# Vision tower on one core: routing tensors in PSUM, one-piece conv split, and ScalarE copies into PSUM as inputs of VectorE

**Profile.** One profiled execution on the slowest core, in us unless ns is written; L12 is line 12 of the kernel. 1 busy time (PEld: TensorE's weight loads), 2 busy tenths in 40 slices (PEclk: granted clock), 3 DMA queues, 4 the chain that ended last, 5 costly groups with the idle time before them and its releaser, 6 DMA issues.

```text
span 897.7 us, 10675 instructions
## 1 busy us (share of the span) xinstructions
PE 580.1 (65%) x2794; PEld 309.8 (35%) x2794; DVE 700.1 (78%) x1015; ACT 479.1 (53%) x719; POOL 655.5 (73%) x547
## 2 busy tenths in 40 slices
PE   2345313486957595559776795769575955695487
PEld 2122101233533353225532462335333532253245
DVE  6526997598899878997899888988899788887133
ACT  3496575565466556746567556654675562432121
POOL 0108679876997699878988698869976998789112
PEclk9655655577976798788957796679757985599589
DMA  9131232113521262225322253233212422141021
GB/s 345 57 107 77 78 141 71 55 58 120 188 88 54 79 216 72 89 78 188 117 88 78 95 175 89 76 119 118 82 47 78 158 71 88 70 162 57 0 72 41
DMA packets 42897, 90.67 MB, mean 101 GB/s; under 512 B 5568, under 2 KB 28480, under 8 KB 41568
## 3 DMA queue, kind: packets, MB, share of 16 engines
q1 hardware_dynamic: 42848, 90.18, 30.1%
HBM read 85.57 MB, written 3.54 MB: 99 GB/s over the span
## 4 chain that ended last, share of the span: by engine, by line
DVE 26%; issue 25%; PE 19%; POOL 17%; ACT 6%; DMA 3%; SPq 2%; DVEq 1%; POOLq 1%; ACTq 0%
POOL hc L1529 7%; PE pf L707 6%; POOL work L1549 5%; PE pf L528 4%; POOL ya L1538 3%; DVE pb L1164 3%; PE pg L528 2%; DVE stats L1088 2%; DVE hs L1172 2%; PE pf L565 2%; DVE pb L1167 2%; DVE pf L1105 1%; SPq L456 1%; PE pf L644 1%; PE pf L643 1%
## 5 line engine op out<-in xcount | busy, mean ns | idle before, releaser
L1529 POOL TENSOR_TENSOR hc<-hs,cg 128x512 f32<-128x512 f32 x192 | 254.2, 1324 | 129.8 <-DVE hs L1172 126.5
L1172 DVE TENSOR_TENSOR_SCAN hs<-decay,pb 128x512 f32<-128x512 f32 x192 | 234.4, 1221 | 44.3 <-ACT decay L927 15.4
L1538 POOL TENSOR_TENSOR ya<-ya,hc 128x512 f32<-128x512 f32 x192 | 250.7, 1306 | 15.5 <-POOL hc L1529 0.7
L626 PE MATMUL pb<-bc,sel 96*128 96x512 bf16 x128 | 64.0, 500 | 136.4 <-DVE hs L1172 131.8
L707 PE MATMUL pf<-w,work 128*128 128x192 f32 x576 | 119.7, 355 | 17.1 <-POOL work L1549 14.2
L707 PEld LDWEIGHTS pf<-w,work 128*128 128x128 f32 x576 | 101.3, 203 | 40.7 <-POOL work L1549 31.8
L1549 POOL TENSOR_TENSOR work<-work,cwg 128x512 f32<-128x512 f32 x64 | 81.2, 1270 | 35.3 <-DMA cwg<-cw_home 18.4
L927 ACT ACTIVATE decay<-dt,a_neg 128x504 f32<-128x504 f32 x128 | 89.4, 704 | 23.7 <-DVE hs L1172 14.1
L1164 DVE TENSOR_TENSOR pb<-pb,ut 128x512 f32<-128x512 f32 x128 | 87.7, 685 | 8.9 <-PE pb L626 6.1
L819 ACT ACTIVATE xn<-h,shift,rstd 128x192 f32<-128x192 f32 x68 | 31.7, 536 | 76.7 <-POOL shift L1506 76.7
L528 PE MATMUL pf<-x_parts,w_hi 128*128 128x512 f16 x240 | 71.7, 411 | 0.2 <-DVE work L1258 0.2
(11 more groups left out here) (194 smaller groups left out, 1131.8 us busy)
## 6 DMA issues: line engine op xcount, KB each, us to landing
cg<-c_home SPq DMA_DIRECT2D x64, 512.0 KB, 3.7
cg<-c_home SPq DMA_DIRECT2D x128, 128.0 KB, 3.9
cwg<-cw_home SPq DMA_DIRECT2D x32, 512.0 KB, 4.3
xs<-in_x_dram SPq DMA_DIRECT2D x8, 1536.0 KB, 7.4
out_dram<-h SPq DMA_DIRECT2D x8, 384.0 KB, 2.7
work<-in_w_dram SPq DMA_DIRECT2D x2, 1152.0 KB, 11.8
w<-in_w_dram SPq DMA_DIRECT2D x1, 864.0 KB, 14.6
cg<-in_in_w_dram SPq DMA_DIRECT2D x1, 704.0 KB, 7.9
```

Source lines behind the costliest of these rows:

```text
L626: last = mm(dst[:], sel[:, n, :], bc[par][:, :], start=True, stop=True)
L1172: v.tensor_tensor_scan(hs[u % H_RING], decay[u % A_RING], b[:], 0.0, ALU.mult, ALU.add).then_inc(s_h_ready, 1)
L1529: g.tensor_tensor(hc[u % Y_RING], hs[u % H_RING], cg[slot][:, j, :], ALU.mult).then_inc(s_hc_ready, 1)
L1538: g.tensor_tensor(dst, dst, hc[u % Y_RING], ALU.add).then_inc(s_y_added, 1)
```

**Timings so far.**

| what | value |
|---|---|
| median of 3 runs | 899.13 us (897.78 to 900.15) |
| the profiled execution's own time | 899.52 us |
| its span, first to last instruction | 897.7 us |
| DVE busy | 700.1 us (78%) |
| POOL busy | 655.5 us (73%) |
| PE busy, PEld busy | 580.1 us (65%), 309.8 us (35%) |
| ACT busy | 479.1 us (53%) |
| granted TensorE clock, mean | 0.753 |

**Reference program.**

```python
h = tok(x)                      # quantised patch embedding: 768 -> 192
h = h + mixer(layernorm(h))     # state-space mixer
h = h + ffn(layernorm(h))       # 8 experts, top 2, and a shared one
# mixer
x_in, z = split(x @ in_w.T + in_b)
x_conv = silu(conv3(x_in) + conv_b)
delta = softplus(x_conv @ delta_w.T + delta_b)
B, C = x_conv @ B_proj_w.T, x_conv @ C_proj_w.T     # 16 states
h_t = exp(delta_t * A) * h_(t-1) + delta_t * B_t * x_t ;  y_t = sum_n h_t C_t
out = ((y + x_conv * D_param) * silu(z)) @ out_w.T + out_b
# ffn, per token
s = sigmoid(x @ gate_w.T) + gate_bias
# 4 groups of 2 experts: keep the 2 groups with the largest sums,
# of the 4 experts left keep 2; weights = scores / (their sum + 1e-6)
y = sum_e w_e * (silu(x @ w1_e) * (x @ w3_e)) @ w2_e + shared expert
```

**Patch.** Four things are done. (1) The group sums, leads, ranks, the masked scores and the inverse of the weights' sum move from SBUF tiles into columns of `G[1]`; where an instruction needs two copies of the same tensor, one is in SBUF and one in PSUM, so the group sums and the masked scores are each computed twice. (2) `xc_high` and `xc_low` work on 768 columns in one instruction each. (3) ACT copies `xc` into `zh` in slot 21 (`xc_copy`), and `step_inputs` reads it there. (4) ACT copies `zs` into `zh` in slot 23 (`zs_copy`) and a quarter of `ya` into the free half of `G[1]` in slot 0 (`y1_copy`); `mixer_out` reads both there and makes part A of `yg` first.

```diff
-              delta_evac=8, ..., shift_x=(13, 14), relu=18, abs=19,
+              delta_evac=8, ..., shift_x=(13, 14), y1_copy=0, xc_copy=21, zs_copy=23, relu=18, abs=19,
...
+        gsum_p, g_rank, g_out, masked_p, e_rank = (
+            G[1][:, first:first + TT * n].rearrange("p (t e) -> p t e", e=n)
+            for first, n in ((32, 4), (112, 4), (128, 4), (144, E), (432, E)))
+        g_lead = G[1][:, 48:112].rearrange("p (t a b) -> p t a b", a=4, b=4)
+        e_lead = G[1][:, 176:432].rearrange("p (t a b) -> p t a b", a=8, b=8)
+        winv = G[1][:, 464:464 + TT]
...
-                for part, src in enumerate((rest_hi, rest_lo)):
+                for part, src in enumerate((xc_hi, xc_lo)):
...
-                        sp.dma_start(xc_rest[part * DR:(part + 1) * DR, toks], src[rows, :]).then_inc(s_xc_rest, 16)
+                        sp.dma_start(xc_rest[part * DR:(part + 1) * DR, toks], src[rows, B]).then_inc(s_xc_rest, 16)
...
             def in_z(c):
+                wait(pe, s_ut_ready, c)
...
-                f(xc_hi[:], xc[par][:, A], ACT.Copy, scale=in_scale[:, 1:2])
-                f(rest_hi[:], xc[par][:, B], ACT.Copy, scale=in_scale[:, 1:2]).then_inc(s_xc_hi, 1)
+                f(xc_hi[:], xc[par][:], ACT.Copy, scale=in_scale[:, 1:2]).then_inc(s_xc_hi, 1)
...
+            def xc_copy(c, par, post):
+                act.wait_ge(s_zs_ready, c + 1)
+                if post:
+                    act.wait_ge(s_eg_ready, (c - 1) * EX)
+                f(zh, xc[par][:], ACT.Copy).then_inc(s_xc_copied, 1)
+
+            def zs_copy(c, par, post, pre):
+                if post:
+                    act.wait_ge(s_eg_ready, c * EX)
+                if pre:
+                    act.wait_ge(s_ut_ready, c + 2)
+                f(zh, zs[par][:], ACT.Copy).then_inc(s_zs_copied, 1)
+
+            def y1_copy(c, par):
+                act.wait_ge(s_y_added, (c + 1) * NU)
+                f(G[1][:, HALF:2 * HALF], ya[par][:, CH + HALF:], ACT.Copy).then_inc(s_y1_copied, 1)
...
-                v.scalar_tensor_tensor(xc_lo[:], xc[par][:, A], in_scale[:, 1:2], xc_hi[:], ALU.mult, ALU.subtract)
-                v.scalar_tensor_tensor(rest_lo[:], xc[par][:, B], in_scale[:, 1:2], rest_hi[:], ALU.mult,
+                v.scalar_tensor_tensor(xc_lo[:], xc[par][:], in_scale[:, 1:2], xc_hi[:], ALU.mult,
                                        ALU.subtract).then_inc(s_xc_lo, 1)
...
-                v.tensor_tensor(ut[par][:], dt[par][:], xc[par][:], ALU.mult).then_inc(s_ut_ready, 1)
+                dve.wait_ge(s_xc_copied, c + 1)
+                v.tensor_tensor(ut[par][:], dt[par][:], zh, ALU.mult).then_inc(s_ut_ready, 1)
...
-                v.tensor_tensor(yb[:], ya[par][:, CH:CH + HALF], ya[par][:, CH + HALF:], ALU.add)\
-                    .then_inc(s_yb_ready, 1)
-                v.tensor_tensor(yg[:, A], ya[par][:, A], zs[par][:, A], ALU.mult).then_inc(s_yg_ready, 1)
+                dve.wait_ge(s_zs_copied, c + 1)
+                v.tensor_tensor(yg[:, A], ya[par][:, A], zh[:, A], ALU.mult).then_inc(s_yg_ready, 1)
+                dve.wait_ge(s_y1_copied, c + 1)
+                v.tensor_tensor(yb[:], ya[par][:, CH:CH + HALF], G[1][:, HALF:2 * HALF], ALU.add).then_inc(s_yb_ready, 1)
                 dve.wait_ge(s_yb_ready, c + 1)
-                v.tensor_tensor(yg[:, B], yb[:], zs[par][:, B], ALU.mult).then_inc(s_yg_ready, 1)
+                v.tensor_tensor(yg[:, B], yb[:], zh[:, B], ALU.mult).then_inc(s_yg_ready, 1)
...
-                v.tensor_tensor(gsum[:], pairs[:, :, :, 0], pairs[:, :, :, 1], ALU.add).then_inc(s_gsum_ready, 1)
+                v.tensor_reduce(gsum[:], pairs, AX.X, ALU.add)
+                v.tensor_reduce(gsum_p, pairs, AX.X, ALU.add).then_inc(s_gsum_ready, 1)
...
-                lead(g_lead, gsum[:], 4).then_inc(s_glead_ready, 1)
+                lead(g_lead, gsum_p, gsum[:], 4).then_inc(s_glead_ready, 1)
...
-                v.tensor_tensor(masked[:].rearrange("p t (g j) -> p t g j", j=2),
-                                biased[:].rearrange("p t (g j) -> p t g j", j=2),
-                                g_out[:].unsqueeze(3).broadcast_to([P, TT, 4, 2]), ALU.add).then_inc(s_masked_ready, 1)
+                for dst in (masked[:], masked_p):
+                    last = v.tensor_tensor(dst.rearrange("p t (g j) -> p t g j", j=2),
+                                           biased[:].rearrange("p t (g j) -> p t g j", j=2),
+                                           g_out.unsqueeze(3).broadcast_to([P, TT, 4, 2]), ALU.add)
+                last.then_inc(s_masked_ready, 1)
...
-                lead(e_lead, masked[:], 8).then_inc(s_elead_ready, 1)
+                lead(e_lead, masked_p, masked[:], 8).then_inc(s_elead_ready, 1)
```

More of the change, by code:

```diff
@@ L75 @@
 ACT_AT = dict(copy1=0, x_evac=2, conv_tanh=3, scale_x=(0, 1), xc_high=4, z_evac=5, norm_apply2=5, copy2=7, gate_tanh=8, scores=9,
-              delta_evac=8, bc_high=7, bc_mid=8, y_init=11, cw_rows=11, lift_x=(11, 12), shift_x=(13, 14), relu=18, abs=19,
+              delta_evac=8, bc_high=7, bc_mid=8, y_init=11, cw_rows=11, lift_x=(11, 12), shift_x=(13, 14), y1_copy=0, xc_copy=21, zs_copy=23, relu=18, abs=19,
               exp=20, ln=20, norm_apply1=22)
@@ L159, in build @@
         xc = [sb(f"xc{i}", [P, PK]) for i in range(2)]
-        xc_hi, xc_lo, xc_rest = (sb(name, [P, CH], F16) for name in ("xc_hi", "xc_lo", "xc_rest"))
-        rest_hi, rest_lo = (sb(name, [P, HALF], F16) for name in ("rest_hi", "rest_lo"))
+        xc_hi, xc_lo = (sb(name, [P, PK], F16) for name in ("xc_hi", "xc_lo"))
+        xc_rest = sb("xc_rest", [P, CH], F16)
         zs = [sb(f"zs{i}", [P, PK]) for i in range(2)]
@@ L190, in build @@
         gsum = sb("gsum", [P, TT, 4])
-        g_lead = sb("g_lead", [P, TT, 4, 4])
-        g_rank = sb("g_rank", [P, TT, 4])
-        g_out = sb("g_out", [P, TT, 4])
         masked = sb("masked", [P, TT, E])
-        e_lead = sb("e_lead", [P, TT, 8, 8])
-        e_rank = sb("e_rank", [P, TT, E])
         e_w = sb("e_w", [P, TT, E + 1])
         wsum = sb("wsum", [P, TT])
-        winv = sb("winv", [P, TT])
         cw = sb("cw", [P, TT, 32])
@@ L297, in build @@
         s_ut_ready = sem("ut_ready")
+        s_xc_copied = sem("xc_copied")
+        s_zs_copied = sem("zs_copied")
+        s_y1_copied = sem("y1_copied")
         s_bc_hi = sem("bc_hi")
@@ L960, in misc @@
                     x_evac(i + 1)
+                if post and slot == ACT_AT["y1_copy"]:
+                    y1_copy(i - 1, 1 - par)
+                if pre and slot == ACT_AT["xc_copy"]:
+                    xc_copy(i + 1, 1 - par, post)
+                if slot == ACT_AT["zs_copy"]:
+                    zs_copy(i, par, post, pre)
                 if pre and slot == ACT_AT["conv_tanh"]:
@@ L1044, in _ @@
                 softplus(0, step)
+            xc_copy(0, 0, False)
             shift_x(1, 0)
@@ L1052, in _ @@
             c = n_chunks - 1
+            y1_copy(c, 1)
             norm_apply(c, 1, h1)
@@ L1191, in residual, with lead @@
                 last.then_inc(s_h1_ready, 1)
-            def lead(dst, values, n):
-                other = values.unsqueeze(2).broadcast_to([P, TT, n, n])
+            def lead(dst, values_p, values, n):
+                other = values_p.unsqueeze(2).broadcast_to([P, TT, n, n])
                 own = values.unsqueeze(3).broadcast_to([P, TT, n, n])
-                return v.tensor_tensor(dst[:], other, own, ALU.subtract)
+                return v.tensor_tensor(dst, other, own, ALU.subtract)
             def beats(dst, tie, n):
                 floor = tie[:].rearrange("p (a b) -> p a b", a=n).unsqueeze(1).broadcast_to([P, TT, n, n])
-                return v.tensor_tensor(dst[:], dst[:], floor, ALU.is_gt)
+                return v.tensor_tensor(dst, dst, floor, ALU.is_gt)
             def route_groups(c):
```

**Predicted.** DVE was taken to bound the stretch ahead of the expert loop, POOL the loop. Savings of 28.3 + 8.0 + 9.3 + 2.8 = 48.4 us, less 1.0 added, took 899.5 to 852; forecast's own range 845 to 859, full range 841 to 868.

**Outcome.** Run time went down by 5.5%.

The changed kernel takes 849.14 us (median of 4 runs, 847.5 to 850.39); the kernel before, run beside it, 898.45 (897.47 to 900.15). The ratio is 0.9445, 95% interval 0.9429 to 0.9461: 49.3 us less. The profiled execution took 849.76 us, span 848.0, mean granted clock 0.790.

The account below looks back on a forecast made before the run.

Parts of the forecast that it names:

- Routing, 3.4 + 0.64 a body: Routing block ahead of the expert loop, bodies 1 to 7: 3.4 us saved, plus cw's lost wait of 0.64; 28.3 us.
- xc_low, 1.15: Merged split ahead of the routing: one 768-column instruction instead of two saves 1.15 us in bodies 0 to 6, 8.0 us.
- The convolution, 1.85: Convolution start in bodies 2 to 6: 1.85 us earlier, not DVE's full 3.9; 9.3 us in all.
- The cap by `x_evac`: Ahead of the convolution: DVE would idle up to 2 us until ACT's x_evac, limiting the gain to 1.85 us.
- ACT's added work: xc_copy, zs_copy and y1_copy on ACT: 2.1 us a body, nothing on the path while ACT's gaps stand.
- the net of 0.1: x_evac on ACT: moved up 0.6 us through POOL's norm_low, delayed 0.49 by y1_copy; net 0.1 us.
- Body 7 and the tail, 6.3: Last body: 2.8 us at the mixer output and 3.4 + 0.64 at the routing; tail loses 0.4 and 0.1.
- Body 1: First steady-type body: routing 3.4 + 0.64 and xc_low 1.15 saved; nothing at the convolution, where DVE already waited for x_evac.
- PSUM operands, nothing taken, 8 us kept for the range: Sixteen instructions a body with PSUM operands: no cost assumed; upper bound 1.1 us a body; costlier-operand rival 860, chance 0.1.
- ACT and PE do eat part of the first half: Rival: copies and output projection come late ahead of the routing, losing the 9.3 and 8.0 us; 869, chance 0.2.
- DVE's whole saving carries: Rival at the convolution: x_evac moves too because PE's clock rises, 5 x 2 us more saved; 842, chance 0.12.
- The slower rival: Rival in the expert loop: PE loses its clock, at 1.2 GHz the loop lasts 67 us; 1060, chance 0.02.

Follow-up runs that it names:

- g_out_sbuf: The changed kernel with g_out alone back in SBUF, so its instruction reads PSUM and writes SBUF; 859.81 us, ratio 0.9564.
- the parts run alone: Three runs, each the kernel before with one part: routing in PSUM 872.97 us, ACT's three copies 883.56, xc_high and xc_low in one instruction each 895.1.
- route_only: The kernel before with only the routing's tensors moved to PSUM, no ACT copies, split still in two; 872.97 us, ratio 0.9719.
- ut_undone: The changed kernel with the step inputs (ut) reading xc from SBUF again and without xc_copy; 858.17 us, ratio 0.9552.
- warm_both: The changed kernel with unused PE matmuls added, 9 ahead of the delta matmuls and 16 ahead of the first expert's down-projection; 847.54 us, ratio 0.9436.

**Why the prediction was right, and by which steps it wasn't.**

Predicted 852 with 845 to 859 as the forecast's own range; measured 849.14. The mechanism, instructions that end their wait with POOL's and lose it when an operand is in PSUM, is shown by `g_out_sbuf` and by the parts run alone. That the sizes fit so closely is in part luck. The terms give a steady body 3.4 + 0.64 + 1.15 + 1.85 = 7.04 us and it lost 7.05, but in body 4 the convolution gave 0.64 more than predicted and `bc` took 0.63 back.

- *What waits for POOL.* Shown: the same small instruction with an SBUF source and an SBUF result has a median of 1420 ns, with a PSUM source and an SBUF result 174. Not every instruction with SBUF alone waits. The group sum was an addition of two SBUF inputs before and is a reduction of one now, still from SBUF to SBUF; so it lost its wait as it became a reduction, and not by a PSUM operand. Before and after:

```profile
L1212 DVE TENSOR_TENSOR gsum<-biased x8: 175/666/872, 201.6 to 855.8; 128x16 f32<-128x16 f32 x8
```

```profile
L1243 DVE TENSOR_REDUCE gsum<-biased x8: 186/186/188, 201.1 to 806.3; 128x16 f32<-128x32 f32 x8
```

- *Routing, 3.4 + 0.64 a body.* Measured 3.56 + 0.64 (the second group sum and the second masked score start 0.10 us behind the first ones, not 0.21), and 25.2 us in a run of its own against 27.9 by the terms (28.3 less 0.4 in the tail). What was not foreseen is `bc`, which stands behind the routing with two SBUF inputs: it took 0.67 us in body 4 and takes 1.30 now (median of all bodies 0.67 before, 1.15 after). I had listed the instructions that lose their wait, and not those left with one. In `route_only` it takes 0.81.
- *xc_low, 1.15.* Measured 1.15 in body 4, 0.84 to 1.15 in the five steady bodies; as a part 10.0 us in place against the 8.0 predicted (within what the intervals leave open), and 3.1 alone. What makes up the difference (PE's clock, POOL's queue) is argued from body 4 of the two runs.
- *The convolution, 1.85.* Mis-sized: 2.07 to 2.57, 2.49 in body 4. The cap by `x_evac` is as predicted (DVE idle 1.06 us, released by ACT), but `x_evac` moved by 0.65, not by 0.1. What it reads, PE's projection (L531), starts 0.96 us earlier. The row that shows why is in PE's timeline, before and after:

```profile
453.60 0.61 PE L626 MATMUL pb<-bc,sel 96*128 96x512 bf16 x1 [4.14 <-DVE hs L1172]
454.00 0.63 PE L547 MATMUL pf<-ident,xh 128*128 128x128 f16 x4
```

```profile
432.96 0.61 PE L630 MATMUL pb<-bc,sel 96*128 96x512 bf16 x1 [3.19 <-DVE hs L1203]
433.37 0.63 PE L550 MATMUL pf<-ident,xh 128*128 128x128 f16 x4
```

  The turn of the normed tokens (L547, L550) stands in PE's queue behind a spread that waits for DVE's scan, and that scan comes behind `ut`: 9.60 us after the embedding row before, 8.64 after. I had followed POOL's 0.6 us on that chain and not DVE's 0.95. `ut_undone` shows it. And `y1_copy` moves the next start by 0.31, not 0.49: 0.96 - 0.31 is the 0.65.
- *ACT's added work.* Right in kind: the big copies are nearly hidden, and `y1_copy` stands on the path, as the net of 0.1 had it.
- *Body 7 and the tail, 6.3.* Measured 9.2. Up to the routing 4.0 us came instead of the mixer's 2.8; `ut`'s 0.94 counts there too, since no convolution caps it, and it was left out. The routing gave 3.8 and `cw` 0.64 (4.04 predicted). The rest, 0.8 where 0.5 of loss was expected, came behind the routing and was not traced further.
- *Body 1*: 5.3 against 4.04 + 1.15 = 5.2, which is luck: the way from `xc_low` to the routing got shorter by 0.07 us (12.75 to 12.68), not by 1.15; the convolution gave 0.3, and 0.8 came behind `cw`. *Body 0 and the start*: 0.07 against 0.65. The first scan comes 0.85 us later (67.06 against 66.21; DVE is idle ahead of it for 2.94 us instead of 2.20, about the 0.8 of `xc_copy`), and body 0 gives 0.92 back.
- *PSUM operands, nothing taken, 8 us kept for the range.* Measured against the SBUF minimum: `g_out` 182 against 176 ns, `g_rank` 232 against 220, `e_rank` 432 against 420, `cw` 186 against 191, `ut` 954 against 958. That is 12 ns at most for a small instruction and nothing for a large one; sixteen make 0.2 us a body at most. The Trainium skill, "VectorE: DVE Perf Modes", section on the TRN2 errata, gives 120 cycles for a PSUM source against 58 for an SBUF source, 62 more, by that page's 0.96 GHz an estimate of 65 ns for each instruction. The trace disagrees, and the measurement decides.

Of the rivals, none came as a whole. ACT and PE do eat part of the first half (0.50 and 1.06 us of DVE's idle time), less than their 869 asked for. Of "DVE's whole saving carries" a part came, as `x_evac` moved, but through the scan and PE's queue and not through PE's clock. The slower rival has no trace: the loop of body 4, from `cw` to the next embedding row, has a granted clock of 0.92 in the kernel before (41.0 us, of which 0.64 is the wait of `cw`) and in the changed one (40.5).

**What to carry to other kernels.**

Compare minimum and median of the same instruction. Where they differ by up to one instruction of GpSimd and the minimum lies where GpSimd idles, move one operand into PSUM: even a 16-column instruction then saves up to 1.2 us. Then list the instructions that are left with SBUF on both sides; the first one behind the freed stretch can inherit a wait, as `bc` did here. And where another engine caps a gain, follow its own chain back to the engine that is being freed: part of the gain may come through it.

**What was not expected of the hardware.**

- The kind of instruction matters as well as the place of its operands: with SBUF alone, `tensor_scalar` on 16 columns waited 1.2 us and a reduction to 16 columns never did (186 to 188 ns), nor did one of 256 columns (420 ns in every body of the kernel before). Why, no run here tells.
- A PSUM operand costs an instruction of 16 to 256 columns 12 ns at most.
- PE's level differs between repeats of the same work: in `warm_both` the same delta matmuls stand 0.43 us apart in body 4 from the second on and begin 0.22 apart in body 6, and that body's stretch up to the routing had a mean granted clock of 0.64 in 14.1 us, behind a loop at 1.00; its twin in the changed kernel had 0.80 in 11.5 us, behind a loop at 0.92. Single bodies differ by 1 to 2 us with it. That it is the reason why the parts of the change do not add up, beside POOL's queue, is argued and not shown.
